# Down projection with tokens on the PSUM partitions, in three passes over the banks

### Which function is being tuned?

```python
INTER, HIDDEN = 2752, 1024
x = layernorm(x + attention(x))                            # x: (2, 1024, 1024) float32
gate, up = (x / 128) @ w_gate.T, (x / 128) @ w_up.T        # ternary weights times one scale
inter   = silu(gate) * up
inter_q = trunc(clip(inter * 128, -128, 127))              # int8
down    = inter_q.astype(float32) @ w_down.T               # (tokens, 2752) x (2752, 1024)
ffn     = trunc(clip(down * 128, -128, 127))               # int8
out     = layernorm(x + ffn)
```

### What was edited?

In the down projection a 128x128 block of `inner` is now the loaded operand and a 128x512 block of weights the moving one, so that a result has 128 tokens on the partitions and 512 output channels in one bank. There are 16 such results in a chunk. Three passes make them: output channels 0 to 511 for all eight token tiles, then channels 512 to 1023 for four token tiles, then the same channels for the other four. Weights are loaded and split in groups of at most three tiles; 16 groups cover all weights once, and five groups are loaded a second time for the third pass. Three buffers hold the groups, five at the end of the last chunk. The transposes are gone; the steps on ScalarE and VectorE work on 128x512 tiles with three pairs of buffers. The order in which the next chunk's token operands are loaded and split is changed, and in the last chunk the last four token tiles are closed and normalised one by one.

```diff
-WHOLE = KT - 1
+PASSES = ((0, range(0, 8), (0, 1, 2, 3, 4, 5, 6, 7)),
+          (1, range(0, 4), (8, 9, 10, 11, 12, 13, 14, 15)),
+          (1, range(4, 8), (14, 15, 13, 16, 17, 18, 19, 20)))
+D_TILES = ((3, 6), (6, 9), (9, 11), (11, 14), (14, 17), (17, 20), (20, 22), (0, 3),
+           (3, 6), (6, 9), (11, 14), (14, 17), (17, 20), (0, 3), (9, 11), (20, 22),
+           (3, 6), (6, 9), (11, 14), (14, 17), (17, 20))
+D_BUFS = (1, 0, 2, 1, 0, 1, 2, 0, 1, 2, 0, 1, 2, 0, 1, 2, 1, 2, 0, 1, 2)
+D_LAST_BUFS = D_BUFS[:-2] + (3, 4)
+DG = 3
+DSLOTS = 3
...
 # ScalarE, per result tile
+        def drain(chunk, n):
+            tile, slot = chunk * EPILOGUES + n, (chunk * EPILOGUES + n) % DSLOTS
+            act.wait_ge(down_done, tile + 1)
+            if tile >= DSLOTS:
+                act.wait_ge(d_step, (tile + 1 - DSLOTS) * TRUNC_STEPS)
+            ps = down_ps[n if n < FT else n - FT]
+            nc.scalar.activation(trunc_mag[slot], ps, ACT.Abs, scale=128.0).then_inc(d_mag_ready, 1)
+            nc.scalar.activation(trunc_sign[slot], ps, ACT.Sign).then_inc(d_sign_ready, 1)
...
 # VectorE, per result tile
+        def finish_tile(chunk, n):
...
+            nc.vector.tensor_scalar(trunc_val, mag_t, 128.0, ROUND, ALU.min, ALU.add).then_inc(d_step, 1)
...
+            nc.vector.scalar_tensor_tensor(mag_t, trunc_val, ROUND, mag_t, ALU.subtract, ALU.is_gt).then_inc(d_step, 1)
...
+            nc.vector.scalar_tensor_tensor(trunc_near, trunc_val, ROUND, mag_t, ALU.subtract, ALU.subtract
+                                           ).then_inc(d_step, 1)
...
+            nc.vector.tensor_tensor(trunc_near, trunc_near, sign_t, ALU.mult).then_inc(d_step, 2)
...
+            nc.vector.scalar_tensor_tensor(rows, trunc_near, 127.0, rows, ALU.min, ALU.add).then_inc(added, 1)
...
+            nc.vector.bn_stats(stats[:, t, hid_half, :], rows).then_inc(counted, 1)
+            if hid_half:
...
+                nc.vector.bn_aggr(moments[:, t, :], stats[:, t, 0:2, :]).then_inc(moments_ready, 1)
...
 # VectorE, order in the second and third pass
+            for n in range(10, 14):
+                split_d(chunk, n)
+                finish_tile(chunk, n - 6)
+                if not last and n > 11:
+                    split_x(chunk + 1, "a12", (2 * n - 24, 2 * n - 23))
+            split_d(chunk, 14)
+            split_d(chunk, 15)
+            finish_tile(chunk, 8)
+            finish_tile(chunk, 9)
...
+            split_d(chunk, 16)
+            finish_tile(chunk, 10)
...
+            split_d(chunk, 17)
             if not last:
-                split_x(chunk + 1, "a12", (2, 3))
...
+                split_x(chunk + 1, "s3", range(HK))
+            finish_tile(chunk, 11)
...
+            split_d(chunk, 18)
             if not last:
+                invert(chunk, 0, HK)
+                split_x(chunk + 1, "s2", range(HK))
+                split_d(chunk, 19)
+                split_d(chunk, 20)
                 split_rest(chunk + 1)
...
+                split_x(chunk + 1, "a22", range(HK))
+                finish_tile(chunk, 12)
+                split_x(chunk + 1, "s1", range(HK))
+                finish_tile(chunk, 13)
+            else:
...
+                for t in range(HK, FT - 1):
+                    finish_tile(chunk, FT + t + 1)
+                    invert(chunk, t, t + 1)
+                    if t % 2 == 0:
+                        scale_row(t)
+                invert(chunk, FT - 1, FT)
+                scale_row(FT - 1, slice(0, HT))
...
 # TensorE
-                for half in halves:
-                    last = nc.tensor.matmul(ps[:, half * HT:(half + 1) * HT], w[h][:, c, :],
-                                            inner[:, half, h * PIECE + c, :],
-                                            start=(start and n == 0), stop=rest)
+        def down(chunk, n, t, opens, closes):
+            b, (low, high) = d_buf(chunk, n), D_TILES[n]
+            half, rows = t // HK, slice(t % HK * P, t % HK * P + P)
+            parts = [(c, part) for c in range(low, high) for part in ((down_hi, down_lo) if c < GTILES else (down_hi,))]
+            for i, (c, part) in enumerate(parts):
+                last = nc.tensor.matmul(down_ps[t].rearrange("p (j x) -> p j x", x=P), inner[:, half, c, rows],
+                                        part[b][:, :, c - low, :], start=opens and i == 0,
+                                        stop=closes and i == len(parts) - 1)
             return last
...
-        def turn_quant(chunk, j):
-            count = j + chunk * WHOLE
-            pe.wait_ge(d_step, count * TRUNC_STEPS + TRUNC_STEPS)
-            pe.wait_ge(added, count * 2)
-            for t in range(FT):
-                last = nc.tensor.transpose(quant_ps[:, t, :], near[:, t * P:(t + 1) * P], ident_bf[:])
-            last.then_inc(turned, 1)
+        def down_group(chunk, at_pass, n, order=None):
+            hid_half, tiles, groups = PASSES[at_pass]
+            opens, closes = n == groups[0], n == groups[-1]
...
+            for t in order or tiles:
+                if opens and at_pass > 0:
+                    pe.wait_ge(d_sign_ready, chunk * EPILOGUES + t + 1)
+                elif opens:
+                    open_bank(chunk, t)
+                last = down(chunk, n, t, opens, closes)
...
```

More of the change, by code:

```diff
@@ L197, in memory @@
             sb(second_half, f"x1t{u}", [P, KT, P])
+    with ExitStack() as down:
+        for name in ("trunc_val", "trunc_mag2", "trunc_mag0", "trunc_mag1"):
+            sb(down, name, [P, HT])
+        for name in ("trunc_near", "trunc_sign2", "trunc_sign0", "trunc_sign1"):
+            sb(down, name, [P, HT], BF16)
     for name in ("val", "mag"):
@@ L235, in memory @@
         split_pair(rest, "rest", [P, KT, P])
[L236 to L240, removed]
+    sb(ctx, "under_a11", [P, 66, P])
+    with ExitStack() as last_down:
+        split_pair(last_down, "down3", [P, HID_TILES, DG, P])
+        sb(last_down, "under_down4", [P, 8, P])
+        split_pair(last_down, "down4", [P, HID_TILES, DG, P])
     split_pair(ctx, "a11", [P, HK, HT])
@@ L1024, in later_programs @@
     rest_raw = m["rest_raw"][:]
-    down_raw, down_hi, down_lo = ([buf[:] for buf in pair_of(n)] for n in ("down_raw", "down_hi", "down_lo"))
+    down_raw, down_hi, down_lo = ([m[f"down{b}_{part}"] for b in range(5)] for part in ("raw", "hi", "lo"))
+    trunc_mag, trunc_sign = ([m[f"trunc_{n}{u}"][:] for u in range(DSLOTS)] for n in ("mag", "sign"))
+    trunc_val, trunc_near = m["trunc_val"][:], m["trunc_near"][:]
     y = [buf[:] for buf in pair_of("y")]
@@ L1262, in load_after, with load_d, store_row @@
             load_pair(par, n + 2)
[L1264 to L1276, removed]
+        def load_d(chunk, n):
+            b, (low, high) = d_buf(chunk, n), D_TILES[n]
+            earlier = [i for i in range(n) if d_buf(chunk, i) == b]
+            if earlier:
+                sp.wait_ge(*d_released(chunk, earlier[-1]))
+            elif n == 0:
+                sp.wait_ge(t_made, t_count(chunk, PAIRS - 1, "t4"))
+                sp.wait_ge(multiplied, product_count(chunk, PAIRS - 1, "t1"))
+            elif n == 1:
+                sp.wait_ge(w_ready, split_count(chunk, PAIRS - 1, "t4"))
+                sp.wait_ge(multiplied, product_count(chunk, PAIRS - 1, "b22"))
+            elif n == 2:
+                sp.wait_ge(multiplied, product_count(chunk, PAIRS - 1, "t4"))
+                sp.wait_ge(summed, sum_count(chunk, PAIRS - 1, 3))
+            hid_half = 0 if n < 8 else 1
+            h, c = low // PIECE, low % PIECE
+            blocks = w_d.rearrange("(a j h) p c x -> a h p j c x", a=2, h=2)[hid_half, h, :, :, c:c + high - low, :]
+            sp.dma_start(d_rows(down_raw[b], n), blocks.rearrange("p j c x -> p j (c x)")).then_inc(d_in[b], 16)
+        def store_row(chunk, t):
+            half, n = t // HK, t % HK
+            for by, count in zip(normed, norm_count(chunk, t)):
+                if count:
+                    sp.wait_ge(by, count)
+            row = chunk * FCH + t * P
+            sp.dma_start(out[row:row + P, :], y[half][:, n, :]).then_inc(y_stored[half], 16)
         def load_x_tile(i, u):
@@ L1334, in sync @@
             if chunk > 0:
-                store_half(chunk - 1, 1)
+                for t in range(HK, FT):
+                    store_row(chunk - 1, t)
             loop(sp, beside_stores, (PAIRS - 3) // 2 - beside_stores, load_two, peel=0)
             load_after(chunk, first(n_last - 2))
[L1339 to L1344, removed]
+            for n in range(3):
+                load_d(chunk, n)
             if not last:
@@ L1360, in sync @@
                              ).then_inc(y_in, 16)
-            for j in range(2, KT):
-                for h in range(2):
-                    load_d(chunk, h, j)
-                if not last:
[L1365 to L1369, removed]
+            if last:
+                load_d(chunk, 19)
+                load_d(chunk, 20)
+            for n in range(3, 19 if last else 21):
```

(240 more changed lines are left out.)

343 lines of the change are left out of this document (164 added, 179 removed).

### What did one profiled run look like?

The page is one execution under the profiler, slowest core; times in us unless marked ns, Lnnn a source line. Parts: engine busy times, 40 slices in busy tenths (PEclk is TensorE's granted clock), DMA queues, the critical chain, the costliest instruction groups (busy, mean ns, idle before and its releaser), DMA issues.

```text
span 1989.9 us, 28858 instructions
## 1 busy us (share of the span) xinstructions
PE 1948.1 (98%) x10376; PEld 1588.4 (80%) x10376; DVE 1358.8 (68%) x1879; ACT 974.7 (49%) x1278; POOL 166.2 (8%) x92
## 2 busy tenths in 40 slices
PE   8999999999999999999999999999999999999997
PEld 6878888888877777788888888888788888888885
DVE  3234676676679976887777777566987777776455
ACT  4335666666667742644444445223654544445222
POOL 0001111112123322000000002000000000002000
PEclk9999999999999999999999999999999999999998
DMA  6458457657667468311111113654331111104222
GB/s 203 142 174 280 126 170 240 195 181 229 182 218 242 159 173 293 116 64 61 45 63 42 63 42 108 216 165 157 127 106 42 63 42 63 48 37 172 73 72 86
DMA packets 210002, 262.63 MB, mean 132 GB/s; under 512 B 106640, under 2 KB 164112, under 8 KB 205968
## 3 DMA queue, kind: packets, MB, share of 16 engines
q1 hardware_dynamic: 209936, 261.76, 40.9%
HBM read 198.82 MB, written 62.91 MB: 132 GB/s over the span
## 4 chain that ended last, share of the span: by engine, by line
PE 87%; DVE 5%; SPq 2%; ACT 2%; DMA 2%; issue 1%; ACTq 0%; DVEq 0%
PE bank L2161 37%; PE tile_ps L882 25%; PE bank L2202 16%; PE proj_ps L937 4%; PE pv_ps L905 1%; PE scores_ps L894 1%; PE bank L1197 1%; SPq L1217 1%; DVE s_lo L1735 1%; SPq L412 1%; DMA w_raw<-in_w_qkv 1%; DMA o_raw<-o_scratch 0%; DVE t_lo L1735 0%; DVE x_lo L730 0%; PE turn_ps L949 0%
## 5 line engine op out<-in xcount | busy, mean ns | idle before, releaser
L882 PE MATMUL tile_ps<-x_hi,w_hi 128*128 128x512 f32 x768 | 302.8, 394 | 9.5 <-DVE x_lo L730 9.3
L882 PE MATMUL tile_ps<-x_lo,w_hi 128*128 128x512 f32 x768 | 300.1, 391 | 0.0
L882 PE MATMUL tile_ps<-x_hi,w_lo 128*128 128x512 f32 x768 | 299.8, 390 | 0.0
L735 DVE TENSOR_TENSOR w_lo<-w_raw,w_hi 128x1024 fp32r<-128x1024 f32 x96 | 127.5, 1328 | 229.7 <-ACT w_hi L584 228.0
L2202 PE MATMUL bank<-inner,down_hi 128*128 128x512 f32 x704 | 226.8, 394 | 1.4 <-DVE down_lo L1735 1.4
L2202 PE MATMUL bank<-inner,down_lo 128*128 128x512 f32 x672 | 215.3, 392 | 0.0
L2161 PE MATMUL bank<-s_hi,t_hi 128*128 128x512 f32 x504 | 199.4, 396 | 3.3 <-issue 2.8
L2161 PE MATMUL bank<-s_hi,t_lo 128*128 128x512 f32 x504 | 198.3, 393 | 0.0
L2161 PE MATMUL bank<-s_lo,t_hi 128*128 128x512 f32 x504 | 196.7, 390 | 0.0
L882 PEld LDWEIGHTS tile_ps<-x_hi,w_hi 128*128 128x128 f32 x768 | 144.8, 189 | 44.5 <-DVE w_lo L735 7.7
L882 PEld LDWEIGHTS tile_ps<-x_hi,w_lo 128*128 128x128 f32 x768 | 144.8, 189 | 30.5
(11 more groups left out here) (175 smaller groups left out, 3724.7 us busy)
## 6 DMA issues: line engine op xcount, KB each, us to landing
w_raw<-in_w_qkv SPq DMA_DIRECT2D x96, 512.0 KB, 3.8
pair_raw<-in_w_gu SPq DMA_DIRECT2D x84, 512.0 KB, 4.3
qkv_scratch<-stage SPq DMA_DIRECT2D x96, 256.0 KB, 3.0
down_raw<-in_w_d SPq DMA_DIRECT2D x32, 704.0 KB, 4.2
q_in<-qkv_scratch SPq DMA_DIRECT2D x8, 1024.0 KB, 6.6
k_in<-qkv_scratch SPq DMA_DIRECT2D x8, 1024.0 KB, 8.4
v_in<-qkv_scratch SPq DMA_DIRECT2D x8, 1024.0 KB, 11.2
o_scratch<-o_out SPq DMA_DIRECT2D x16, 512.0 KB, 7.7
```

The lines of the kernel that those rows point to most:

```text
L735: nc.vector.tensor_tensor(w_lo[s][:], w_raw[s][:], w_hi[s][:].bitcast(F32), ALU.subtract).then_inc(w_ready[s], 1)
L882: last = nc.tensor.matmul(tile_ps[s][:], w[s][:, k, :], x[:, k, :], start=(k == 0 and n == 0), stop=(k == KT - 1 and n == 2))
```

### What were the times without the change?

| What | Value |
|---|---|
| time, median of 3 runs | 1988.29 us (1986.73 to 1989.67) |
| the profiled execution's own time | 1991.66 us |
| its span in the profile | 1989.9 us |
| TensorE busy, products | 1948.1 us (98%) |
| VectorE busy | 1358.8 us (68%) |
| ScalarE busy | 974.7 us (49%) |
| DMA, mean over the span | 132 GB/s |
| share of TensorE in the chain that ended last | 87% |

### Did it help?

Run time went up by 0.55%.

| | before | after |
|---|---|---|
| median of 7 runs | 1989.08 us (1986.25 to 1992.17) | 2000.19 us (1997.46 to 2004.5) |
| ratio, with its 95% interval | 1 | 1.0055 [1.0046, 1.0064] |
| span of the profiled execution | 1989.9 us | 1998.8 us |
| TensorE busy | 1948.1 us | 1948.5 us |
| first to last product of the down projection, chunk 0 | 161.4 us | 166.7 us |

The change made the kernel 11 us slower; the prediction had 10.8 us faster. The stages are compared by their lengths, since the first product of the down projection starts anywhere from 1222 to 1228 us in the traces, whatever was changed behind it (1228.2 us before, 1225.4 us after: 2.8 of the spans' difference lie there).

What follows compares the result with a forecast made beforehand. The prediction took TensorE to bound the kernel in the down projection and summed 1988.3 - 8 - 2.5 - 3.3 + 3 = 1977.5 us, between 1969 and 1988, with 0.78 for faster by over 0.2%.

Steps and rivals of the forecast that it cites:

- transposes of TensorE and holes beside them removed: Down projection: TensorE's turns of the quantised result go, 7.8 us, about 7 ahead of the last product; 8 us with small holes.
- pace of the products: Down projection: products keep number, width and one operand load each, so they stay at 0.232 us each.
- new waits for weights: Second and third pass: VectorE's finishing and split, 5.6 us, match TensorE's 24 products of a group; 3 us of new waits.
- chunk boundary: Four of five token splits move ahead of the boundary, two finish steps come behind it; 2.5 us of 3.7 lost comes back.
- behind the last product: After the last product: one transpose step less, fewer statistics, half-width scaling, earlier stores, less VectorE's row before; together 3.3 us gained.
- the strongest way to a slower kernel: Later passes: finish steps delay splits in every group, 1.5 us for 13 groups in two chunks, 39 us; slower had 0.09.
- the 3.7 us that were to shrink: Chunk boundary before: TensorE issued 32 and 38 products in two 10 us stretches where 43 fit, while VectorE split five token operands.

### Why was the prediction wrong?

In the profiled executions the kernel lost 8.9 us (11.1 by the medians). By the lengths of the stages, with what the prediction had:

| term | predicted | measured |
|---|---|---|
| transposes of TensorE and holes beside them removed | -8 us | -8.2 us (161.4 less 687 x 0.2290, twice) |
| pace of the products | 0 | +5.9 us (0.2290 to 0.2333 us, 2 x 687 distances) |
| new waits for weights; measured with the slow clock behind them, which the prediction had no term for | +3 us | +16.8 us (6.4 in chunk 0, 10.4 in chunk 1) |
| chunk boundary | -2.5 us | +1.9 us |
| behind the last product | -3.3 us | -4.8 us |
| ahead of the down projection, scatter between traces | 0 | -2.8 us |

**The main cause** is one wait, ahead of the last four weight groups of the last chunk. TensorE stood still for 6.4 us and then ran at 1.2 GHz for a while, with products mostly 0.43 us apart and not 0.23: 1.8 us more. With the group it waited for left out of load and split (another group's weights multiplied in its place), the kernel took 1989.64 us, 10.5 us less than the changed kernel and level with the kernel before (1.0005, interval 0.9995 to 1.0014). The stage with the wait gave 8.4 of the 10.5 us (170.7 to 162.3 us from its first to its last product); in its trace the rest lies in stages which that edit doesn't touch and which vary by as much from trace to trace. The Trainium skill's page "TensorE: Matmul & The Clock Gate", section "What's actually happening", says that the array is throttled by default to 1.2 GHz and that activity releases it; the trace agrees, with a granted clock of 0.50 in the 4 us behind the wait and 0.99 in the 20 us that follow.

**The step that failed** is the estimate of the waits in the second and third pass. The prediction set VectorE's work for a group, 5.6 us, against TensorE's 24 products, 5.6 us, and counted 3 us of waits. The two are nearly as long: a finish step, put at 3.8 us, took 4.1 to 4.2, and with the split VectorE took 5.9 us in the last chunk, 6.6 us where it also scales a row. But the prediction compared rates where a chain had to be followed. A group's raw weights are loaded where the low part of the group before lies, so the load starts only when TensorE lets that go: 4.4 to 5.2 us of load, 1.5 of cast and 1.8 of subtraction follow each other, 8.5 us with no queue at all. The group in question takes the buffer that TensorE lets go one group of products (5.6 us) ahead of the point where, in the last chunk, all four closing groups must be ready, because the last token tiles are closed one by one. That leaves 2.9 us of waiting, and VectorE's finish steps and a row's scaling in front of the split make 6.4 of it. With the split moved ahead of them the wait measured 2.9 us and the kernel 1996.08 us. The prediction named the finish steps that hold back the splits as the strongest way to a slower kernel, but put it in every group and at 39 us; it came in one place, with 3.5 us, and the late load beside it was not named. The half clock behind a wait was not in the sum at all.

**The pace** was taken as unchanged, since number, width and operand loads of the products are the same. It wasn't: 0.2333 us a product, 0.2290 before. With the operands in their old roles and all else as changed the pace was 0.2289 us (that kernel took 1998.5 us, as longer waits for weights and a further stretch at half clock took back more than half); with the weights laid out in one run instead of four pieces it stayed at 0.2333. So it comes with `inner` as the loaded and the weights as the moving operand. Why that costs 4 ns is open, and whether it is the role itself or the values that are loaded and moved is not separated. It takes back most of what the transposes gave. The prediction's own figure of 0.232 us, from 22 products in 5.10 us, includes the restart between two transpose batches and was too coarse to see such a difference.

**The transposes** and **the stretch behind the last product** went as predicted in kind. The first was sized right. The second gave 4.8 us, 1.5 more than predicted: from ScalarE's first step on the last result to the end of the last scaling it took 6.8 us, 8.3 before, and from there to the end of the execution 3.2 us, 6.5 before, where some 1.2 and 2 us of gain had been counted.

**The chunk boundary** was forecast to give 2.5 us back, since four token splits move ahead of it. It lost 1.9 us. Of the 3.7 us that were to shrink, 2.8 were one wait, near 1412 us before; it was still there with 2.2 us. Three finish steps of 4.1 us each, where two had been counted, and two token splits stand in VectorE's queue ahead of it. And a new wait came, 1.8 us for the low part of `b21`, a block of gate and up weights. The move relieved VectorE of splits and loaded it with finish steps in the same place. No run took these out, so this part is read from the traces only, and the loss is not in each of them: in two of the seven traces of kernels that share this part of the program, TensorE ran at half clock behind the wait near 1370 us, the new wait was absent or 0.2 us, and gate and up took 422.3 and 422.7 us, where the others had 424.2 to 424.3. This suggests, and does not show, that time lost just ahead of the boundary is not added to that wait, as VectorE catches up in it.

**The waits at the start of the down projection** (2.1 us in chunk 0, 1.7 us in chunk 1) were not forecast, nor was one of 2.0 us near 1373 us, ahead of the last groups of chunk 0. The load of the fourth weight group took 14 to 17 us, issued right behind 4 MB of residual rows. With these moved behind a later group, the wait in chunk 1 went (1.8 us won), while in chunk 0 one of 2.4 us came two groups later behind a store, and the kernel took 2001.57 us. So no gain in time is shown for that edit.

### What carries over to other kernels?

When a rewrite makes buffers smaller and the loads more frequent, follow one buffer round its circle (release, load, cast, subtract, use) and compare that sum, with what the in-order queues put between, with the work that the engine has left; a comparison of busy times per group hides it. Look first where the rhythm breaks: where several groups must be ready at once, as at a tile-by-tile close, the slack of all of them is that of the last. Before the roles of loaded and moving operand are exchanged, the pace of the product is to be measured, not assumed.

### What did the runs show of the hardware?

A product of 512 columns in this format took 0.2290 us with weights loaded and tokens moving, and 0.2333 us the other way round, constant over whole passes, at a granted clock of 1.00. Whether the moving columns lay in one run or in four pieces of 128 made no difference (131 and 130 products in 30 us), nor did a layout that made every load one run of 6 KB per partition move the median landing by more than 0.2 us (4.3 and 4.5 us). A wait of 6.4 us was followed by seven distances of 0.43 us between products, and the wait of 2.1 us near 1255 us by seven such too, while one of 2.0 us near 1373 us and one of 1.7 us near 1847 us were followed by none. It is not the place that decides: in the kernel with the last chunk's late weight group left out, the wait of 2.1 us near 1253 us was followed by none and one of 2.2 us near 1370 us by seven. So a wait of about 2 us cost some 1.5 us more in some traces and not in others, and why is open.
